# TensorE's filler products of the identity matrix left out of all stages of an eight-core attention and expert network

## What was changed

`keep_warm`, its three counts and its eight calls are taken out. Nothing is put in their place, and no semaphore changes.

```diff
-WARM_LN = 8
-WARM_START = 2
-WARM_QUANTISED = 20
...
-def keep_warm(k, bank, count):
-    for _ in range(count):
-        k.nc.tensor.matmul(k.psum[:, bank, 0:P], k.ident[:], k.ident[:], start=True, stop=True)
...  first stage (32 heads)
         start.pe(pe)
-        keep_warm(k, KT, WARM_START)
         ln.pe(pe)
         queries.pe_project(pe, ln.xt_ready)
         project(0)
-        keep_warm(k, KT, 8)
         queries.pe_turn(pe)
-        keep_warm(k, KT, 4)
         for s in range(NT + LO):
             step(s)
...
-        keep_warm(k, KT, 6)
...  expert layers (three times)
-        keep_warm(k, G, WARM_LN)
         ln.pe(pe)
         logits()
...  projections of the last attention
-        keep_warm(k, 0, WARM_LN)
         ln.pe(pe)
...  wide attention, the first of the two alone
-            keep_warm(k, 0, WARM_LN)
             ln.pe(pe)
...  quantised layer
-        keep_warm(k, Y, WARM_QUANTISED)
         for b in range(B):
             pe.wait_ge(step, upto(QUANTISED, b))
```

## The program it belongs to

```python
x = x + _L0_xattn_ref(_layernorm(x), ctx, Wq, Wk, Wv)          # 32 heads of 8, RMS norm of q and k
x = x + _L0_ffn_ref(_layernorm(x), Wr, Wg, Wu, Wd)             # 8 experts, the best 2 of each token
x = x + _L1_xattn_ref(_layernorm(x), ctx, mask)                # one head of 256, masked
x = x + _L1_ffn_ref(_layernorm(x), Wr, Wg, Wu, Wd)             # 8 experts, the best 2
x = x + _L2_xattn_ref(_layernorm(x), ctx, Wq, Wk, Wv, Wo, ...) # 16 heads of 128 on 4 key heads
x = x + _L2_ffn_ref(_layernorm(x), wg, w1, v1, w2)             # 32 experts, the best 8
x = x + _L3_xattn_ref(_layernorm(x), mask, ctx, ctx, wq, wk, wv, wo)
x = x + _L3_ffn_ref(_layernorm(x), kernel, bias)               # rounded to 8 bits before and after
```

## Where the time went without the edit

| | before |
|---|---|
| median of three runs | 658.17 us |
| the profiled execution's own time | 657.64 us |
| its span on core 0, the slowest | 655.9 us |
| spans of the eight cores | 649.5 to 655.9 us |
| mean granted TensorE clock, core 0 | 0.982 |
| mean granted TensorE clock, core 6 (span 649.5 us) | 0.993 |
| TensorE busy | 606.5 us (92%) |
| VectorE busy | 416.2 us (63%) |
| ScalarE busy | 347.7 us (53%) |
| TensorE's share of the chain that ended last | 77% |

### One profiled run, no edit

How to read it: one execution, slowest core, us unless ns; L and a number is a source line. 1 busy time by engine, 2 the same in 40 slices (tenths; PEclk the granted TensorE clock), 3 DMA queues, 4 the chain that set the end, 5 groups by cost and what they waited for, 6 DMA issues and landing times.

```text
span 655.9 us, 12798 instructions; the slowest of 8 cores (649.5 to 655.9 us)
## 1 busy us (share of the span) xinstructions
PE 606.5 (92%) x5151; PEld 445.3 (68%) x5151; DVE 416.2 (63%) x999; ACT 347.7 (53%) x698; POOL 56.1 (9%) x77
## 2 busy tenths in 40 slices
PE   5699999999998999999899999998999998999995
PEld 3345555556996689755467777654677778998684
DVE  5675556552543555699778886897788864433425
ACT  2988887886312322477565554675655532223330
POOL 3000000000131012300000000000000001671000
PEclk9899999999998989999999999999999997999899
DMA  8920000000158604600000000000000000557300
GB/s 241 306 72 2 2 2 2 2 2 3 33 192 299 209 0 152 234 1 0 1 1 1 1 1 1 1 0 1 1 1 1 1 1 1 176 168 222 89 1 12
DMA packets 17316, 40.03 MB, mean 61 GB/s; under 512 B 1922, under 2 KB 12038, under 8 KB 17002
## 3 DMA queue, kind: packets, MB, share of 16 engines
q1 hardware_dynamic: 17258, 39.22, 18.6%
HBM read 39.01 MB, written 0.20 MB: 60 GB/s over the span
## 4 chain that ended last, share of the span: by engine, by line
PE 77%; ACT 11%; DVE 10%; issue 2%; DVEq 0%; ACTq 0%
PE psum L907 12%; PE psum L1682 8%; PE psum L570 7%; PE psum L554 6%; PE psum L1623 6%; PE psum L914 6%; PE psum L526 5%; ACT g_pr L1783 5%; PE psum L1706 4%; PE psum L1692 3%; PE psum L1282 2%; PE psum L1719 2%; PE psum L1642 2%; PE psum L1669 2%; PE psum L1303 2%
## 5 line engine op out<-in xcount | busy, mean ns | idle before, releaser
L907 PE MATMUL psum<-XT,W 128*128 128x200 f32 x448 | 89.1, 347 | 0.0
L645 ACT ACTIVATE a_pr<-psum 128x800 f32<-128x800 f32 (+1 forms) x96 | 80.1, 836 | 10.9 <-PE psum L554 4.3
L971 POOL TENSOR_TENSOR m_h<-m_hu,m_WB 128x200 f32<-128x200 f32 x56 | 37.0, 664 | 544.3 <-ACT m_WB L959 501.1
L907 PEld LDWEIGHTS psum<-XT,W 128*128 128x128 f32 x448 | 79.8, 199 | 0.1
L1794 ACT ACTIVATE g_pt<-psum 128x500 f16<-128x500 f32 (+1 forms) x96 | 44.4, 499 | 66.1 <-PE psum L1692 66.1
L1682 PE MATMUL psum<-g_KT,g_QT 128*100 128x512 f16 (+1 forms) x288 | 64.6, 369 | 12.3 <-ACT g_pr L1783 11.6
L1623 PE MATMUL psum<-g_Wkv,ctx_parts 128*128 128x512 f16 (+1 forms) x288 | 68.4, 379 | 0.0
L1886 DVE TENSOR_TENSOR g_pt<-psum,g_pt 128x500 f16<-128x500 f32 (+1 forms) x96 | 51.7, 568 | 17.1 <-ACT g_pt L1794 17.0
L1874 DVE TENSOR_REDUCE g_mx<-psum 100x1 f32<-100x512 f32 (+1 forms) x96 | 58.4, 654 | 5.4 <-PE psum L1682 4.6
L1682 PEld LDWEIGHTS psum<-g_KT,g_QT 128*100 128x100 f16 x288 | 33.9, 124 | 38.2 <-ACT g_pr L1783 16.9
L946 ACT ACTIVATE m_th<-psum 128x200 f32<-128x200 f32 x56 | 18.9, 337 | 74.0 <-PE psum L907 74.0
(11 more groups left out here) (276 smaller groups left out, 908.3 us busy)
## 6 DMA issues: line engine op xcount, KB each, us to landing
W<-in_L_W SPq DMA_DIRECT2D x28, 768.0 KB, 4.4
c_values<-in_ctx SPq DMA_DIRECT2D x4, 1280.0 KB
h_ctxT<-in_ctxT SPq DMA_DIRECT2D x2, 1444.0 KB, 12.4
g_Wq<-in_L_Wq SPq DMA_DIRECT2D x1, 2048.0 KB, 15.6
g_Wo<-in_L_Wo SPq DMA_DIRECT2D x1, 2048.0 KB, 23.5
c_values<-in_ctx SPq DMA_DIRECT2D x8, 82.0 KB
h_Wkv<-in_L_WkvT SPq DMA_DIRECT2D x1, 512.0 KB, 10.8
g_raw<-in_L_Wk SPq DMA_DIRECT2D x1, 512.0 KB, 5.8
```

What stands on the lines that cost most here:

```text
L645: nc.scalar.activation(pr[0:m, n % 2, r, :, :], k.psum[0:m, bank:bank + 2, 0:4 * S], ACT.Exp).then_inc(exp_done, 1)
L907: last = nc.tensor.matmul(k.psum[:, at + c % BUF, 0:T], weights.gate_up(first + c, n, w), k.XT[:, w, :], start=(w == 0), stop=(w == DC - 1))
```

## Timing with the edit

Slower: a run takes 1.4% more time than it did.

Without the fillers the kernel takes 667.57 us, the median of four runs (667.05 to 668.08), against 658.21 us before: 9.4 us or 1.4% slower, ratio 1.0143 with a 95% interval of 1.0126 to 1.0161.

The account below looks back on a forecast made before the run. The prediction took TensorE, with 77% of the chain that ended last, as the bound. It added 3.7 us for new clock falls and 0.4 us for longer low stretches: 658.17 + 4.1 = 662.3 us, range 658.4 to 667 us.

Parts of the forecast that it names:

- One term of the sum: Transitions other than the first expert and quantised layers: pauses become whole, low clock lasts somewhat longer, 0.4 us more, an estimate.
- The fillers lie beside the chain and taking them out frees almost nothing: Between stages: fillers end before the normalised x arrives, or within a tenth of a microsecond of it.
- One fall costs 1.68 us: Expert layers' first 24 gate products: 4.31 us at full clock, 5.99 us after a fall; 1.7 us expected at the first.
- The quantised layer loses 2.0 us: Quantised layer, behind 40 filler records: a new fall costs 1.7 us, and an estimated 0.3 us for its transposes.
- At the other transitions low stretches last somewhat longer, 0.4 us in all: Other transitions, where core 0 was taken to pay already at the second expert layer: whole pauses add an estimated 0.4 us.
- Nothing for the first stage: First stage: it waits for VectorE and ScalarE, so no loss is counted there.
- The way to the other side: Three transitions: earlier falls end before the products, returning 3 x 1.68 us, giving 656.8 us; chance 0.05 of over 0.2% faster.
- The count of three: Transitions where falls were taken to be paid already with the fillers, each 1.68 us, to be returned without them.
- the sum of 4.1 us: Whole kernel: 3.7 us of new falls at the first expert and quantised layers, plus 0.4 us at the other transitions.

## Looking back

### Why the prediction was wrong

The main cause of the measured 9.4 us is the granted clock at the transitions between stages. The fillers are the products of the identity matrix that the change took out; a transition is the place between two stages where TensorE waits for the layer norm. Without the fillers the clock is at 1.2 GHz for 3.4 us or, mostly, 6.7 us or more at each of the six transitions where fillers had stood, on every core, and TensorE, which bounds the stages behind, does its first products at half speed: the eight of the quantised layer take 3.73 us instead of 1.97. The mean granted clock of the median core went from 0.989 to 0.962. With the fillers cut to 4 columns, which leaves TensorE as many instructions and no more pause than before, the six cores that kept their clock inside the stages still span 660.9 to 664.9 us, as without any (659.7 to 664.8): it is the clock and not the list of instructions.

The prediction gave 662.3 us, in a range of 658.4 to 667 us; 667.57 us is above it. The direction held, and so did the mechanism: falls of the clock, paid where TensorE is busy behind them. One term of the sum was far too small. A piece, in what follows, is the time from the transposes of one layer norm to those of the next. Step by step:

- *The fillers lie beside the chain and taking them out frees almost nothing.* Held. From the last transposes of the first stage to those of the first expert layer's layer norm it is 4.36 us on core 5 with the fillers between and 4.36 us without them.
- *One fall costs 1.68 us.* The price was about right for the 24 products it was read from: 4.31 to 6.06 us in the first expert layer. Its use for the whole transition was too small. The clock was low for 6.7 us, so the transposes and the router's products ahead of them were slow too (0.71 to 0.93 and 0.84 to 1.47 us). The piece grew by 2.6 us on the slowest core instead of 1.7.
- *The quantised layer loses 2.0 us.* Held: 8.9 to 11.1 us on the slowest core, 9.0 to 11.0 by the medians, and with its 20 fillers alone put back the piece is 9.0 us again.
- *At the other transitions low stretches last somewhat longer, 0.4 us in all.* This is the step that failed. By the medians of the cores the first wide attention lost 2.4 us, the second expert layer 2.5, the third 0.9 and the last attention 0.2: 6.0 us. Even against core 0, the slowest before, which had a fall at each of these places already, the slowest core after lost 1.3 + 0.8 - 0.2 + 0.6 = 2.5 us. The prediction read from one core that fillers do not hold the clock there. The others tell otherwise: 25.7 us in the first wide attention on seven cores and 27.4 on core 0, 41.2 us in the second expert layer on five and 42.9 on three. The 8 fillers held the clock on seven and on five of eight cores there, but on two at the third expert layer and on three at the projections, which is why the medians lost little at these two. Where they did not hold it, the fall was mostly half as long (on one core 0.88 over 14 us against 0.76 without them).
- *Nothing for the first stage.* Held by the runs: with its 2, 8 and 4 fillers alone left out the kernel took 658.99 us against 658.83 us, ratio 1.0011 (0.9997 to 1.0024). That the slowest core's first piece is 1.5 us longer after (159.5 against 158.0 us) lies within the scatter of the cores, 158.0 to 159.6 us before and 157.8 to 160.4 after, and the median core's is 0.9 us shorter. The sum, made for one core, had no term for this scatter.
- *The way to the other side: the clock falls earlier and is back before the products begin, which gives back the falls of three transitions.* Half of it happened. The clock fell earlier, with the transposes of the layer norm already at 0.93 us instead of 0.71, but it stayed low for longer, and by the medians none of these pieces became shorter. The count of three was a misreading too: core 0 had falls at four transitions, one of them twice as long, and its pieces there were 8.3 us longer in all than the shortest of any core.

The parts close on the slowest core, from the unrounded pieces: first stage 1.5, first expert layer 2.6, quantised layer 2.2, the four others 2.5, in all 8.8 us of the 8.9 us between the spans of 655.9 and 664.8 us; its first transposes begin 0.1 us later. Of what the sum of 4.1 us lacked, 2.1 us are the four transitions, 1.5 us the first stage's scatter and 0.9 us the first expert layer.

The time of the slowest core hides a part of the loss. Before, the slowest core was one that had falls at most places, 3.6 us above the median core's 652.3 us. After, all cores have them everywhere, and the median core lies only 1.7 us below the slowest. What the change cost a median core was 11 us.

The opposite change bears the cause out. With 12 fillers instead of 8 ahead of each layer norm the falls that were left before went too (25.7, 41.2, 60.4 and 39.1 us for the four pieces, but for one core in one of two profiled executions, with a third expert layer of 62.1 us), and the kernel took 656.53 us against 658.83 us, ratio 0.9961 (0.9942 to 0.9981).

The Trainium skill, in "TensorE: Matmul & The Clock Gate", Part 1: The HAM clock gate, says that the throttled state is the default and that activity releases it. The falls to 1.2 GHz behind the pauses between stages agree with it, the clock over 14 us going from 1.00 to 0.76 when the fillers are left out. The same section warns that one kernel shows a different number of slow products from run to run. The cores of one execution differ in the same way: in the kernel before, the third expert layer's piece is 60.4, 62.1 or 63.7 us in the same program.

### What to carry to other kernels

Before filler products are taken out, or judged useless, look at the granted clock of the stretch behind them on every core and not on the slowest alone: a fall that one core pays in spite of them may be one that seven others are spared. Price a fall by everything that TensorE does while the clock is low, and only where TensorE is what the stage waits for: here leaving the fillers out cost the median core up to 2.7 us at a transition to a stage bound by TensorE and nothing in the first stage, which waits for VectorE. More fillers than the pause holds get in the way: 18 instead of 14 ahead of the first expert layer began its transposes 0.62 us later on every core.

### What the runs showed of the hardware

- TensorE can be busy by its records and still be clocked down. Around the first expert layer's layer norm, with fillers of 4 columns, it was busy for 13.45 of 14 us, and the granted clock of the stretch was 0.63; with 128 columns it was busy for 13.34 us and the clock was 1.00.
- A pause can cost more slow time than it lasts: around a wait of 3.24 us the clock was low for 6.7 us.
- The granted clock can also read 0.81 without a break: with 12 fillers ahead of the layer norms it did so on two cores over 40 us of the last attention, whose piece was 44.4 to 44.7 us there and 39.1 us on the six others.
- The price comes in steps. The second expert layer's piece was 41.2 or 42.9 us on the cores before, the third's 60.4, 62.1 or 63.7 us: each step is the 1.7 us that a fall of 3.4 us takes from busy products.
